# Zero-operand TensorE steps in the first attention turn and the last two turns, and a last LoRA stage in five PSUM banks

## What was changed

Ten zero matmuls run before the first transposes. `zero_step(1)` (one zero matmul) follows each of the two line projections and the query-key projection of sequence 0; `warm_fill` places ten pairs into the attention of sequence 0, `warm` has 30 pairs instead of 12 in turn 7, and the new `warm_late` has 16 pairs in turn 8. Both operands are now zeros. In the last LoRA stage the two outer products go to the two banks of `ps_f`, the hidden halves to `ps_n` and `ps_v`, the output to `ps_s`, and the waits that protected the single bank are dropped there. `zero_bf` is cleared on VectorE instead of GpSimd, and one setup transpose goes to `ps_n` instead of `ps_y`. Some planned times change with it: in turn 7 the FFN's first two steps on PE move ahead (17 to 15.4, 19.6 to 18.1, the second of them now before the second outer product at 18.6), and in every turn of the middle DVE's second `prep` step moves from 24.1 to 22.4.

```diff
-WARM = 12
+WARM, WARM_FILL, WARM_LAST, WARM_LATE, WARM_UP = 12, 10, 30, 16, 10
...
-        "prep": [20.9, 24.1],
+        "prep": [20.7, 22.4],
...
+            "warm_fill": [21, 25.4, 29.8, 34.2, 38.6, 43, 47.4, 51.7, 56.1, 60.5],
...
-            "ffn": [17, 19.6, 23, 23.6, 32.7, 36.4],
-            "mamba": [36.5, 36.6, 36.7, 38.5],
+            "ffn": [15.4, 18.1, 21.5, 22.1, 31.2, 34.9],
+            "mamba": [35, 35.1, 36.1, 38.5],
...
-            "lora_ffn": [5.6, 7.9, 10.6, 13.2, 17.2, 20],
+            "lora_ffn": [5.6, 9.8, 9.9, 10.8, 10.9, 14.5],
+            "warm_late": [1.5, 2.7, 3.9, 5.1, 7.5, 8.7, 9.6, 9.7, 12.3, 13.5, 14.7, 15.8, 17, 18.2, 19.4, 20.6],
...
+        def lora_banks(b):
+
+            if is_last(b):
+                return (ps_f[:, 0], ps_f[:, 1]), (ps_n[:], ps_v[:]), ps_s[:, 0]
+            return (ps_n[:], ps_n[:]), (ps_n[:], ps_n[:]), ps_n[:]
...
+            pe.wait_ge(zero_set, 1)
+            for _ in range(WARM_UP):
+                mm(ps_y[:], zero_bf[:], zero_bf[:].unsqueeze(1).to_broadcast([P, 4, P]))
...
+                    if is_first(f):
+                        zero_step(1)
...
+            def zero_step(n=2):
+
+                for _ in range(n):
+                    mm(ps_y[:], zero_bf[:], zero_bf[:].unsqueeze(1).to_broadcast([P, 4, P]),
+                       start=not summing[0], stop=not summing[0])
+
+            def warm_fill(f):
+
+                for _ in range(WARM_FILL if is_first(f) else 0):
+                    yield
+                    zero_step()
+
             def warm(b):
 
-                for _ in range(WARM):
-                    yield
-                    if is_first(b):
-                        pe.wait_ge(xqT_sb, 1)
-                    else:
+                for _ in range(WARM_LAST if is_last(b) else WARM):
+                    yield
+                    if not is_first(b):
                         pe.wait_ge(yg_sb, b)
-                    for _ in range(2):
-                        mm(ps_y[:], zero_bf[:], ident_bf[:].unsqueeze(1).to_broadcast([P, 4, P]),
-                           start=not summing[0], stop=not summing[0])
+                    zero_step()
+
+            def warm_late(b):
+
+                for _ in range(WARM_LATE if is_last(b) else 0):
+                    yield
+                    pe.wait_ge(yg_sb, b + 1)
+                    zero_step()
...
-                    else:
+                    elif not is_last(b):
                         pe.wait_ge(weff, b * 2 + 1)
...
-                        last = mm(ps_n[:, p * P:(p + 1) * P], odd, even)
+                        last = mm(lo[i][:, p * P:(p + 1) * P], odd, even)
...
-                        pe.wait_ge(weff, b * 2 + 2)
-                    else:
+                        pe.wait_ge(weff, b * 2 + (1 if is_last(b) else 2))
+                    elif not is_last(b):
                         pe.wait_ge(h1_sb, b * 2 + 1)
...
+                if is_last(b):
+                    pe.wait_ge(weff, b * 2 + 2)
```

More of the change, by code:

```diff
@@ L59 @@
         "mamba_out": [14.8],
-        "lora_ffn": [22, 32.9, 41.9],
+        "lora_ffn": [22, 31.8, 41.9],
         "ffn": [25.7, 28.8, 41.1, 45.7],
@@ L105 @@
         "act": {
-            "setup": [1.1, 3.8, 8.2],
+            "setup": [1.1, 4.7, 9.1],
             "prep": [0.7, 4, 8.3, 9.8, 11.4, 12.5, 15.5, 22.4, 26.5],
-            "core": [4.4, 38.9, 39.5, 40.4, 41, 41.6, 43.7, 44.2, 44.7, 45.6, 46.2, 46.7, 47.6, 48.1, 48.7, 49.2,
-                     49.7, 50.2, 50.8, 51.7, 52.2, 52.8, 53.6, 54.1, 54.7, 55.6, 57.1],
+            "core": [4.4, 38.9, 39.5, 40.4, 41, 41.6, 43.7, 44.2, 44.7, 45.6, 46.2, 46.7, 47.6, 48.1, 48.7, 48.8,
+                     49.2, 49.7, 50.3, 51.7, 52.2, 52.8, 53.6, 54.1, 54.7, 55.6, 57.1],
         },
@@ L118 @@
         "pe": {
-            "prep": [0, 8.3, 14, 16, 18, 18.7, 26.3],
+            "prep": [0, 8.3, 14, 16, 18, 19.3, 26.3],
             "setup": [0.8, 6.6, 9.8],
             "core": [18.9, 19.8, 20.7, 22, 22.9, 24.1, 24.8, 25.7, 28.1, 28.7, 29.6, 30.2, 31.5, 31.6, 32.4, 33.6,
[3 rows of a table removed]
[3 rows of a table added]
             "norm_std": [62.7],
+            "warm_fill": [21, 25.4, 29.8, 34.2, 38.6, 43, 47.4, 51.7, 56.1, 60.5],
         },
@@ L176 @@
         "sp": {
-            "lora_ffn": [28, 48.7],
+            "lora_ffn": [28.8, 48.7],
             "rows": [71.4, 73.5, 73.8, 74.2, 74.5, 84, 87.6, 91.2, 94.9],
@@ L190 @@
             "mamba": [45.7, 48.7, 56.4, 60.5, 62.9],
-            "scan": [66.7, 67.4, 71.1, 72.2, 74.7, 75.9, 78.3, 79.5, 82, 83.2, 85.6, 86.8, 88.6, 88.7, 91, 92.2],
+            "scan": [66.7, 67.4, 71.1, 72.2, 74, 75.2, 77.6, 81, 81.2, 82.4, 84.9, 86.1, 87.9, 88, 90.3, 91.5],
         },
         "dve": {
-            "mamba_out": [1, 9, 10.7],
+            "mamba_out": [1, 7.9, 8],
             "norm": [1.9, 5.1, 6.8],
@@ L205 @@
             "lora_ffn": [11.7, 14.6, 18.6, 20.9, 24, 26],
-            "ffn": [17, 19.6, 23, 23.6, 32.7, 36.4],
-            "mamba": [36.5, 36.6, 36.7, 38.5],
+            "ffn": [15.4, 18.1, 21.5, 22.1, 31.2, 34.9],
+            "mamba": [35, 35.1, 36.1, 38.5],
             "scan": [67.7, 71.3, 75, 78.6, 82.3, 85.9, 89.5, 93.2],
-            "warm": [1.5, 2.9, 3, 22.9, 25.4, 31.4, 32.4, 33.4, 34.4, 45.4, 53.4, 79.9],
+            "warm": [1.6, 4.7, 7.8, 10.9, 14, 17.1, 20.2, 23.3, 26.4, 29.5, 32.6, 35.7, 38.8, 41.9, 45, 48.1, 51.2,
+                     54.4, 57.5, 60.6, 63.7, 66.8, 69.9, 73, 76.1, 79.2, 82.4, 85.4, 88.5, 91.6],
         },
@@ L213 @@
         "sp": {
-            "lora_ffn": [22.4, 43.2],
+            "lora_ffn": [22.4, 57.6],
         },
@@ L219 @@
         "act": {
-            "mamba_out": [10.6],
+            "mamba_out": [11.8],
             "lora_ffn": [13.3, 21.8, 31.4],
@@ L223 @@
         "dve": {
-            "mamba_out": [2.8, 5.5, 7.2],
+            "mamba_out": [2.8, 5.5, 8.9],
             "lora_ffn": [12.5, 15.1, 26.2, 27.9],
@@ L445, in build @@
         s_ps, s_max = sem("s_ps"), sem("s_max")
+        zero_set = sem("zero_set")
         mT_ps, m_sb, m_w = sem("mT_ps"), sem("m_sb"), sem("m_w")
@@ L519, in is_first, with is_last @@
             return isinstance(b, int) and b == 0
+        def is_last(b):
+            return isinstance(b, int) and b == BATCH - 1
+        def lora_banks(b):
+            if is_last(b):
+                return (ps_f[:, 0], ps_f[:, 1]), (ps_n[:], ps_v[:]), ps_s[:, 0]
+            return (ps_n[:], ps_n[:]), (ps_n[:], ps_n[:]), ps_n[:]
         def ring_count(b, slot, turn):
@@ L617, in _ @@
             G = nc.gpsimd
-            for t_, v in ((zero_bf, 0.0), (ident, 0.0), (causal, 0.0), (causalT, 0.0), (xT, 0.0), (linesn, 0.0)):
+            for t_, v in ((ident, 0.0), (causal, 0.0), (causalT, 0.0), (xT, 0.0), (linesn, 0.0)):
                 last = G.memset(t_[:], v)
@@ L763, in setup @@
                     A(wguT[:, g, :], ps_f[:, g, 0:FF], ACT.Copy)
-                A(wdT[:, 0:2, :], ps_y[:, 0:2 * P].rearrange("p (c n) -> p c n", n=P), ACT.Copy)
-                A(wdT[0:96, 2, :], ps_y[0:96, 2 * P:3 * P], ACT.Copy).then_inc(s_act0, 1)
+                A(wdT[:, 0:2, :], ps_n[:, 0:2 * P].rearrange("p (c n) -> p c n", n=P), ACT.Copy)
+                A(wdT[0:96, 2, :], ps_n[0:96, 2 * P:3 * P], ACT.Copy).then_inc(s_act0, 1)
             def prep(f):
@@ L915, in lora_ffn @@
                     for c in (2 * i, 2 * i + 1):
-                        last = A(h1T[:, c], ps_n[:, (c % 2) * T:(c % 2 + 1) * T], ACT.Gelu, bias=b1c[:, c:c + 1])
+                        last = A(h1T[:, c], lora_banks(b)[1][i][:, (c % 2) * T:(c % 2 + 1) * T], ACT.Gelu, bias=b1c[:, c:c + 1])
                     last.then_inc(h1_sb, 1)
@@ L991, in layer_norm @@
                 return normalise(w, dst)
+            V.memset(zero_bf[:], 0.0).then_inc(zero_set, 1)
             dve.wait_ge(s_watt, ALL_ATT)
@@ L1178, in lora_ffn @@
                 dve.wait_ge(lo_ps, b * 2 + 1)
-                V.scalar_tensor_tensor(w1e, ps_n[:], lscale[:, 0:1], w1T[:], ALU.mult, ALU.add).then_inc(weff, 1)
+                V.scalar_tensor_tensor(w1e, lora_banks(b)[0][0], lscale[:, 0:1], w1T[:], ALU.mult, ALU.add).then_inc(weff, 1)
                 yield
                 dve.wait_ge(lo_ps, b * 2 + 2)
-                V.scalar_tensor_tensor(w2e, ps_n[:].rearrange("p (n r) -> p r n", r=RC), lscale[:, 0:1], w2T[:], ALU.mult, ALU.add).then_inc(weff, 1)
+                V.scalar_tensor_tensor(w2e, lora_banks(b)[0][1].rearrange("p (n r) -> p r n", r=RC), lscale[:, 0:1], w2T[:], ALU.mult, ALU.add).then_inc(weff, 1)
                 yield
@@ L1185, in lora_ffn @@
                 dve.wait_ge(x3b_sb, b + 1)
-                sum_of(2, ps_n[:, 0:T], x3b)
+                sum_of(2, lora_banks(b)[2][:, 0:T], x3b)
                 (yield from layer_norm(2, b + 1, y_out, (y_stored, b * 16 + 16), b + 2)).then_inc(y_sb, 1)
@@ L1200, in tr @@
                 return nc.tensor.transpose(o, i, ident[0:n, 0:n])
+            summing = [False]
```

(22 more changed lines are left out.)

## What the kernel has to compute

```python
x = _layernorm(x + _L0_attn_ref(x, ...))   # two softmax attentions (standard, line geometry), gated, out_w
x = _layernorm(x + _L0_ffn_ref(x, ...))    # FP4-quantised gate/up/down
x = _layernorm(x + _L1_attn_ref(x, ...))   # Mamba block: conv, scan over 256 steps x 16 states
x = _layernorm(x + _L1_ffn_ref(x, ...))

def _L1_ffn_ref(x, W1, b1, W2, b2, scale):
    lt = jax.lax.dynamic_slice_in_dim(x, 1, 16, axis=1)
    even, odd = lt[:, ::2, :], lt[:, 1::2, :]
    m1 = (even[:, :4, :, None] * odd[:, :4, None, :]).reshape(Bx, Hx, Dx)
    m2 = (even[:, 4:, :, None] * odd[:, 4:, None, :]).reshape(Bx, Dx, Hx)
    h = jnp.einsum('bsd,hd->bsh', x, W1) + scale * jnp.einsum('bsd,bhd->bsh', x, m1) + b1
    h = jax.nn.gelu(h, approximate=False)
    return jnp.einsum('bsh,oh->bso', h, W2) + scale * jnp.einsum('bsh,boh->bso', h, m2) + b2
```

## The kernel as it stood

| what | before |
|---|---|
| time, median of 3 runs | 877.55 us (877.15 to 884.47) |
| profiled execution | 875.38 us, span 873.6 us |
| TensorE matmul busy | 682.0 us (78%) |
| VectorE busy | 634.1 us (73%) |
| ScalarE busy | 426.8 us (49%) |
| chain that ended last | PE 46%, DVE 32%, issue 10%, ACT 7% |
| mean granted TensorE clock | 0.898 of full speed |
| first score pass of sequence 0 (24 steps on PE and DVE) | 48.7 to 73.4 us |
| last Mamba output and LoRA FFN (turn 8) | 846.5 us to the end |

### Profiler output for the unedited kernel

How to read it: one execution, slowest core, us unless ns; L and a number is a source line. 1 busy time by engine, 2 the same in 40 slices (tenths; PEclk the granted TensorE clock), 3 DMA queues, 4 the chain that set the end, 5 groups by cost and what they waited for, 6 DMA issues and landing times.

```text
span 873.6 us, 12454 instructions
## 1 busy us (share of the span) xinstructions
PE 682.0 (78%) x4131; PEld 408.6 (47%) x4131; DVE 634.1 (73%) x1222; ACT 426.8 (49%) x896; POOL 358.6 (41%) x393
## 2 busy tenths in 40 slices
PE   3489748798789878988799878977897879776555
PEld 1344425445554554555555554455544544444124
DVE  1863475887879797878698869978688869653771
ACT  1324433754468266825484547544581458243522
POOL 6640330663249124932194236630491019100740
PEclk9999978998989998998999899988899888977695
DMA  5230310540144104410343014400441032000400
GB/s 139 76 106 27 108 37 8 161 144 6 39 130 157 38 1 148 150 61 0 94 143 122 0 50 147 156 1 16 134 158 49 1 110 101 1 0 8 169 24 7
DMA packets 40456, 66.10 MB, mean 76 GB/s; under 512 B 7281, under 2 KB 29634, under 8 KB 38082
## 3 DMA queue, kind: packets, MB, share of 16 engines
q1 hardware_dynamic: 38242, 64.57, 22.6%
q10 hardware_dynamic: 2176, 1.05, 0.4%
HBM read 57.68 MB, written 7.86 MB: 75 GB/s over the span
## 4 chain that ended last, share of the span: by engine, by line
PE 46%; DVE 32%; issue 10%; ACT 7%; POOL 2%; DMA 1%; SPq 0%; DVEq 0%; ACTq 0%; POOLq 0%
PE ps_s L1196 13%; PE ps_y L1196 9%; PE ps_f L1196 9%; PE ps_v L1196 8%; PE ps_n L1196 5%; DVE shared L1157 5%; DVE mx L1056 4%; POOL shared L726 2%; DVE shared L1162 1%; DVE bn L969 1%; DVE qamax L939 1%; ACT ps_f L901 1%; PE ps_f L1200 1%; DVE fmem L950 1%; DVE z L1101 1%
## 5 line engine op out<-in xcount | busy, mean ns | idle before, releaser
L726 POOL TENSOR_TENSOR shared<-u,bcrow 128x512 f32<-128x512 f32 x128 | 205.5, 1635 | 108.5 <-DVE u L1146 102.1
L1157 DVE TENSOR_TENSOR_SCAN shared<-ps_f,shared 128x512 f32<-128x512 f32 x128 | 150.7, 1209 | 20.9 <-PE ps_y L1196 7.4
L1056 DVE TENSOR_REDUCE mx<-ps_s 128x2 f32<-128x512 f32 (+1 forms) x192 | 127.5, 687 | 50.0 <-PE ps_s L1196 48.4
L1196 PE MATMUL ps_s<-stack_mem 72*128 72x128 bf16 (+3 forms) x1024 | 151.4, 269 | 10.2 <-ACT probs L818 4.6
L1196 PE MATMUL ps_y<-shared,ident 128*128 128x512 f32 x256 | 123.8, 616 | 20.8 <-DVE shared L1162 20.8
L901 ACT ACTIVATE ps_f<-delta,amat 128x255 f32<-128x255 f32 x256 | 110.2, 475 | 32.6 <-DVE shared L1157 18.6
L818 ACT ACTIVATE probs<-ps_s 128x512 f32<-128x512 f32 x192 | 106.7, 596 | 32.5 <-PE ps_s L1196 32.0
L1196 PEld LDWEIGHTS ps_s<-stack_mem 74*128 74x128 bf16 (+1 forms) x1024 | 87.5, 106 | 73.0 <-issue 22.1
L1162 DVE TENSOR_TENSOR shared<-shared,bcrow 128x1024 f32<-128x1024 f32 x64 | 91.5, 1429 | 2.2
L1196 PEld LDWEIGHTS ps_y<-shared,ident 128*128 128x128 f32 x256 | 46.0, 194 | 70.4 <-issue 37.5
L1196 PE MATMUL ps_s<-causalT,ident_bf 128*128 128x256 bf16 (+1 forms) x192 | 64.9, 339 | 5.8 <-DVE mparts L1063 5.8
(11 more groups left out here) (209 smaller groups left out, 1044.7 us busy)
## 6 DMA issues: line engine op xcount, KB each, us to landing
bcrow<-bc_dram SPq DMA_DIRECT2D x64, 512.0 KB, 4.0
stack_mem<-stack_dram SPq DMA_DIRECT2D x96, 192.0 KB
stack_dram<-parts SPq DMA_DIRECT2D x24, 256.0 KB, 2.3
x_tm<-in_L_attn_x_dram ACTq DMA_DIRECT2D x8, 128.0 KB, 2.2
xb<-in_L_attn_x_dram SPq DMA_DIRECT2D x8, 128.0 KB, 2.1
out_dram<-y_out SPq DMA_DIRECT2D x8, 128.0 KB, 2.1
fmem<-in_L_attn_conv_w_dram SPq DMA_DIRECT2D x1, 512.0 KB
lmem<-in_L_ffn_W_dram SPq DMA_DIRECT2D x2, 256.0 KB
```

The costliest lines, as they stand in the source:

```text
L726: G.tensor_tensor(bx[:, j % 2, c], u[:, c].unsqueeze(1).to_broadcast([P, 2, T]), bcrow[:, j % RING, 0], ALU.mult).then_inc(bx_sb, 1)
L1056: V.tensor_reduce(mx[:, a, min(i, 1), hd[0]:hd[-1] + 1:2], ps_s[:, n % 2].rearrange("p (h n) -> p h n", h=len(hd)), AX.X, ALU.max).then_in ...
L1157: V.tensor_tensor_scan(hs[:, j % HB, c].rearrange("p n t -> p (n t)"), ps_f[:, c, :], bx[:, j % 2, c].rearrange("p n t -> p (n t)"), 0.0, ...
L1196: return nc.tensor.matmul(o, lhsT, rhs, start=start, stop=stop, **kw)
```

## On the chip

The kernel now needs 1.2% less time.

The changed kernel took 865.94 us, median of 4 runs (865.0 to 875.18), beside 881.01 us for the kernel before (877.15 to 890.11, 4 runs). The ratio is 0.9878, with a 95% interval of 0.9828 to 0.9927: 1.2% faster, or about 10.7 us. The ratio, taken over fast runs alone (those within 1.5% of the fastest), is closer to one than the quotient of the two medians, which lie 15.1 us apart. The profiled execution after took 866.0 us, its span is 864.2 us.

The account below looks back on a forecast made before the run. The bound was taken as TensorE at its lower clock, in series with short VectorE and ScalarE steps. Savings of 8, 4 and 5 us summed to 17 us, giving 861 us, between 853 and 869 us.

Parts of the forecast that it names:

- turn 8: Last LoRA stage: zero steps keep the clock up, five banks hide VectorE and one Gelu; about 8 us saved.
- turn 7: FFN gate product before the outer product (2.07 us), maybe upper clock (1.35 us less), fewer slow products later; 4 us saved.
- the first attention turn: Attention of sequence 0: fill steps raise the clock by 55 to 60 us, speeding weighted sums; 5 us saved.
- the middle turns: Turns between the first and the last two: one VectorE step changes, worth about nothing.
- The way to a slower kernel that I named: Clock stays low, about 25 pairs delay real products, some 20 us against 5 saved: about 892 us; over 1% slower 0.03.
- these projections: Earlier projections in the first attention turn: gain little, because the setup that follows waits for its weights.

## Afterwards

### Why the prediction was right in direction and too large

The prediction was 861 us, 17 us less than 877.55, the sum of 8 us in turn 8, 4 in turn 7 and 5 in the first attention turn, and nothing in the middle turns. Measured were 1.2% (ratio 0.9878, interval 0.9828 to 0.9927), about 10.7 us of the 881.01 us that the kernel before took beside it; 861 of 877.55 us would be 0.981, outside the interval. By the two profiles, whose spans differ by 9.4 us, turn 8 gave 8.3 us, turn 7 gave 1.0, the start 4.0, and turns 1 to 6 took 4.0 back. So the terms that were wrong are turn 7, by 3 us, and the nothing that I put for the middle turns, by 4. Turn 8 is the last Mamba output and LoRA FFN, turn 7 the last turn with an FFN and a scan; a turn ends at VectorE's gated product of its sequence's scan.

**The main cause of the measured gain is the last LoRA stage in five PSUM banks, in turn 8.** Turn 8 went from 27.86 to 19.52 us. With the five banks put alone into the kernel before it took 22.32 us: 5.5 of the 8.3 us. That rests on the traces of turn 8. The whole kernel's time can't show it: the banks alone measured 0.9849 of before (0.979 to 0.9908), which cannot be told from the whole change, but the single bank with zero steps in its waits measured 0.9858 (0.9804 to 0.9912). The banks act twice. They hide three waits of 0.84, 0.84 and 0.93 us, in which TensorE stood for VectorE or ScalarE. And with the waits gone the products stand back to back, and in both executions with the banks and no zero steps in turn 8 the clock was at its upper level before the output product began: 2.05 us instead of 3.78. The zero steps of turn 8 come on top: with the banks they take a further 3.1 us (22.58 without them, 19.52 with them), as the granted clock of the turn is 1.00 instead of 0.73. In another execution of the same turn 8 the clock fell in mid-stage, and it took 20.82 us; so they bring 1.5 to 3.1 us in these traces.

The Trainium skill, page "TensorE: Matmul & The Clock Gate", section "What's actually happening", says that the lower clock is the default and that activity releases it. The trace agrees for turn 8 as a whole: TensorE's matmuls were busy for 13.92 of 27.86 us before and for 14.48 of 19.52 us after, and the granted clock was 0.56 and 1.00. It does not tell of the falls without a gap that the last section shows.

**Turn 8: right size, wrong shares.** I put 8 us there and 8.3 came. But I credited the clock to the zero steps and the banks with their waits only. With the steps kept and the stage back in a single bank, turn 8 took 26.29 us: both outer products ran at the upper clock and then it fell, and the hidden halves took 2.07 us each as before. So the steps without the banks bring 1.6 us, and 3.8 (24.06 us) when two pairs stand in each wait. The way to a slower kernel that I named, a low clock with zero steps in front of the products, showed at the end of that single-bank stage: four zero matmuls took 1.7 us before the output product, which then began 3.58 us after the second hidden half instead of 3.01. The turn as a whole was still 1.6 us shorter.

**Turn 7: the step that failed.** I put 4 us there, for the FFN's gate product ahead of the LoRA stage's second outer product, for that product at the upper clock, and for fewer slow products later; 1.03 us came (90.75 to 89.72). The gate product did begin 2.9 us earlier (773.22 to 770.34 us), but the lead shrank on the way: the second outer product now stands between it and the up product, which ended 1.8 us earlier, the down product 1.2, the turn 1.0. The gate still ran in 2.55 us (2.71 before), and the down product, in 2.93 us at the lower clock (2.34 before), began only after TensorE had been idle for 2.56 us behind VectorE's quantising and for 1.14 us behind ScalarE, which has the LoRA stage's norm ahead of the copy in its order. Nothing holds the zero steps back until a gap opens: TensorE ran them as soon as it came to them, twenty in a burst of 6.18 us, and then it stood idle for 4.59 us all the same. Nor is the reorder a gain by itself: with the new order and the old 12 pairs turn 7 took 93.92 us in the one execution profiled, 3.2 longer than before: the up product fell to the lower clock (2.55 us against 1.35), and eight zero matmuls stood for 3.4 us before the down product. By that one trace the 18 added pairs are worth 4.2 us, and 3.2 of them repay the reorder.

**The first attention turn: nearly the size, mostly another reason.** I put 5 us there, for fill pairs that raise the clock; the last weighted sum began 4.0 us earlier (93.56 to 89.56 us). Without the fill pairs it began at 90.76 us, so 2.8 of the 4.0 were there without them. Of these, 1.2 us are seen in the first score step, which moved ahead and began at 47.43 instead of 48.66 us; the last projections of sequence 0 before it took 0.73 us each instead of 1.28. I had said that these projections bring little. How the other 1.6 us arose was not taken apart, and the clock's rise in a given execution may be part of it. The fill pairs did not hold the clock in that execution: it was granted at 1.00 from 55 to 65 us, as forecast, but at 0.67 and 0.64 up to 75 us. In another with the pairs it was 1.00 throughout, and the last weighted sum began at 86.73 us. At the end of that stretch, the gated product of sequence 0, executions with fill pairs stood at 190.00 to 194.38 us and the one without at 191.67: the pairs' own worth is inside this spread.

**The middle turns: not nothing, but not the change.** In the two profiles they gave back 4.0 us (559.73 to 563.70 us in sum). The changed instructions are not needed for that: the kernel before with the five banks alone has the old code there and took 563.26. One turn of the same 516 matmuls takes 91.2 to 97.5 us, at a granted clock of 0.94 to 0.88. My sum was built on one execution of before whose middle turns were the shortest of the eight traces (its time was 875.38 us; 13 further runs of the kernel before had a median of 880.73). The moved VectorE step and the zero operand show no price: turns 1 to 5 with a granted clock of 0.93 take 92.46 to 93.50 us before and 92.35 to 93.56 after.

The same page and section of the Trainium skill says that the clock's monitor runs freely and is not reset when a kernel starts. By that rule equal code gets the clock at different points in different executions. The trace agrees: turn 1 of the old code began at 195.3 us in two executions and took 93.42 us in one and 96.92 in the other.

What stays open: how the 10.7 us of the ratio split, since single runs of one kernel lie up to 13 us apart and the kernels of this study, at 0.985 to 0.992, overlap in their intervals. The split by stages rests on one to five traces for each stage, and turn 8's 5.5 us do not account for the whole 1.5% that the five banks alone measured.

### What to carry to other kernels

Where short products alternate with short steps of other engines through one PSUM bank, look for two things that more banks can bring: the waits that they hide, and products that run at 2.4 GHz once they follow one another (5.5 us here, of which 2.6 are waits). Steps that only keep TensorE busy are worth placing where they fill a gap that is on the path and shorter than they can fill; in front of a long wait they run out at once, and the clock can be low when it ends (here four products took 3.45 us behind such a wait, 1.98 us later on). Before summing gains of a few us from one trace, look at how far equal stretches of that trace differ by themselves (91.2 to 97.5 us here).

### What the runs showed of the hardware that was not expected

The clock can fall while TensorE is issuing without a gap: with the zero steps in the single bank's waits, products and steps followed one another from 848.45 us on, and from about 854 to 857 us they ran at 1.2 GHz (granted clock 0.50 from 854 to 856 us), four zero matmuls in 1.65 us where the same four took 1.04 us two us earlier. In the single-bank stage with its waits open the fall came at the same place, behind the second outer product, whose operands have a single row. The five banks do not rule it out either. In the kernel with turn 7's old pairs, whose turn 8 is that of the whole change, matmuls followed one another from 853.29 us on, and the clock fell behind the outer products, at about 858 us (granted 1.00 from 857 to 858 us, 0.50 from 859 to 860): the second hidden half took 1.91 us, where it took 1.03 with the whole change.

```profile
857.39 1.32 PE L1209 MATMUL ps_n<-x3T,lmem 128*128 128x256 f32 x4
858.50 1.91 PE L1209 MATMUL ps_v<-x3T,lmem 128*128 128x256 f32 x4
```

With the whole change itself, and in the kernel without the fill pairs, the clock did not fall there (granted 1.00 in turn 8). Why it fell in the other executions stays open.
